# First loads regrouped, and the second pair embedded ahead of the first norm

**Trace summary.** The page is one execution under the profiler, slowest core; times in us unless marked ns, Lnnn a source line. Parts: engine busy times, 40 slices in busy tenths (PEclk is TensorE's granted clock), DMA queues, the critical chain, the costliest instruction groups (busy, mean ns, idle before and its releaser), DMA issues.

```text
span 345.6 us, 9012 instructions
## 1 busy us (share of the span) xinstructions
PE 280.9 (81%) x3260; PEld 227.1 (66%) x3261; DVE 201.6 (58%) x444; ACT 143.4 (42%) x250; POOL 153.7 (44%) x176
## 2 busy tenths in 40 slices
PE   2307967999799969995877549999999999999990
PEld 1103644686477837683665439898989899898960
DVE  5084878388947796678245254564748384755320
ACT  1011643484276527760551305462637354544310
POOL 6026450161533852343260632666736556465602
PEclk9855998999899998998698557999999999999995
DMA  6858110101000010101055761278888686924200
GB/s 176 256 152 277 46 53 1 40 4 31 12 30 13 4 39 2 41 4 40 3 160 124 232 219 12 51 224 254 238 257 249 224 268 207 310 71 138 62 11 19
DMA packets 30414, 39.35 MB, mean 114 GB/s; under 512 B 6599, under 2 KB 19693, under 8 KB 30378
## 3 DMA queue, kind: packets, MB, share of 16 engines
q10 hardware_dynamic: 13598, 18.36, 17.4%
q1 hardware_dynamic: 13708, 15.55, 15.3%
q0 software_dynamic: 3072, 4.97, 5.2%
HBM read 34.82 MB, written 4.46 MB: 114 GB/s over the span
## 4 chain that ended last, share of the span: by engine, by line
PE 68%; DVE 12%; DMA 10%; issue 4%; POOL 2%; ACT 1%; ACTq 1%; POOLq 1%; DVEq 0%
PE SC L1308 21%; PE PV L1731 8%; PE X L1731 8%; DVE smax L1036 6%; DMA pos_sb<-in_pos 4%; DMA id_list<-ids,place 3%; PE SC L1388 3%; PE SC L1543 3%; PE PV L1308 3%; PE PV L1323 2%; PE X L1308 2%; DMA w_emb_hl<-rows_x,idx_early 2%; PE SC L1555 2%; PE SC L1548 2%; PE X L1638 2%
## 5 line engine op out<-in xcount | busy, mean ns | idle before, releaser
L1308 PE MATMUL SC<-w_emb_hl,w_hi 128*128 128x208 f16 x512 | 71.9, 258 | 2.2 <-issue 2.2
L1308 PE MATMUL SC<-w_emb_hl,w_lo 128*128 128x208 f16 x256 | 66.1, 258 | 0.0
L1308 PEld LDWEIGHTS SC<-w_emb_hl,w_hi 128*128 128x128 f16 x512 | 49.1, 100 | 4.2 <-issue 2.6
L873 ACT ACTIVATE w_emb_hl<-SC,b_gate 128x208 f32<-128x208 f32 x64 | 27.7, 432 | 52.9 <-PE SC L1308 50.6
L596 POOL TENSOR_TENSOR pack<-qk,pack 128x256 f16<-128x256 f32 x24 | 15.7, 673 | 56.2 <-ACT pack L749 56.2
L1273 DVE SCALAR_TENSOR_TENSOR w_lo<-w_raw,w_hi 128x1024 f16<-128x1024 f32 x28 | 34.4, 1227 | 9.9 <-ACT w_hi L894 9.8
L1246 DVE SCALAR_TENSOR_TENSOR u<-SC,b_lin,w_emb_hl 128x208 f32<-128x208 f32 x64 | 26.0, 430 | 22.1 <-ACT w_emb_hl L873 22.0
L1731 PE MATMUL PV<-w_raw,u 128*104 128x256 f32 x128 | 38.5, 382 | 0.0
L1731 PE MATMUL X<-w_raw,u 128*104 128x256 f32 x128 | 38.1, 379 | 0.0
L1036 DVE TENSOR_REDUCE smax<-SC 128x8 f32<-128x1024 f32 (+2 forms) x28 | 31.6, 1154 | 4.0 <-PE SC L1423 4.0
L698 POOL DMA_INDIRECT out<-O,idx_out x16 | 25.0, 1565 | 17.1 <-issue 10.4
(11 more groups left out here) (213 smaller groups left out, 596.0 us busy)
## 6 DMA issues: line engine op xcount, KB each, us to landing
w_raw<-in_w ACTq DMA_DIRECT2D x64, 256.0 KB, 4.9
w_raw<-in_w SPq DMA_DIRECT2D x32, 256.0 KB, 6.1
patch_sb<-in_patches SPq DMA_DIRECT2D x4, 303.0 KB, 4.0
rows_h<-h SPq DMA_DIRECT2D x8, 128.0 KB
rows_x<-x_hl SPq DMA_DIRECT2D x8, 128.0 KB
w_emb_hl<-in_w_emb ACTq DMA_DIRECT2D x3, 256.0 KB, 5.1
w_raw<-in_w_qkv SPq DMA_DIRECT2D x1, 768.0 KB, 13.6
h<-in_txt SPq DMA_DIRECT2D x8, 91.0 KB
```

The lines of the kernel that those rows point to most:

```text
L873: act.activation(sigm[:, k % 2, :], up_banks[k % 4][:, TT:2 * TT], ACT.Sigmoid, scale=1 / WS, bias=b1_gate[u][:, k:k + 1]).then_inc(sig_do ...
L1308: ins = pe.matmul(dst, a, b, start=(n == 0), stop=(n == len(terms) - 1))
```

**Timings so far.**

| what | value |
|---|---|
| median of 3 runs | 344.81 us (343.86 to 345.0) |
| the profiled execution's own time | 347.86 us |
| span of the profiled execution | 345.6 us, mean granted clock 0.896 |
| busy, share of the span | PE 81%, DVE 58%, POOL 44%, ACT 42% |
| chain that ended last, by engine | PE 68%, DVE 12%, DMA 10%, issue 4%, others below 3% |
| the positions' load in that chain | 4% of the span |
| moved over the span | 39.35 MB, mean 114 GB/s |

**Reference program.**

```python
def reference(x, txt, ...):              # x (8, 3, 96, 96), txt (8, 128, 256), float32
    tokens = einsum('bnf,df->bnd', patches(x), w) + b        # 36 patches of 768 values
    h = concat([cls_token, tokens]) + pos                    # 37 rows an image
    h = concat([h, txt], axis=1)                             # 165 rows of 256
    Q, K, V = split(layernorm(h) @ W_qkv.T)                  # 16 heads of 16
    p = softmax(causal(rope(Q) @ rope(K).T / 4))
    h = h + (p @ V) @ W_o.T
    n = layernorm(h)
    e = argmax(softmax(n @ router_w + router_b))             # one of 8 experts a token
    a, g = split(n @ w1[e] + b1[e])                          # 1024 each
    return h + (a * sigmoid(g)) @ w2[e] + b2[e]
```

**Modification.** Class token, bias and positions become one array of 128 rows that the host lays out, and go in one load on SP's queue. The text of a pair becomes one array in the token buffer's shape, zeros included, and goes in one load; the zero fills of the token buffers go. The first 192 columns of the constants go in a load of their own, ahead of pair 1's patches, and the others behind them; QKV weights and four small loads move from SP's queue to ACT's. Patches get a second buffer. Pair 1 is embedded right behind pair 0, into a bank of its own, and its additions and moments stand ahead of the rotation of pair 0. The split of the QKV weights is cut in two, the copy of `head_sel` moves from DVE to ACT, the other casts go behind the first norm, and the first group of scores of pair 0 stands ahead of its last turn.

The diff, without the declarations of tiles' arguments and signals:

```diff
_at = 0
-for _name, _n in (("ident", 128), ("ident_x", 128), ("mask_main", MAIN), ("mask_main_x", MAIN), ("mask_t_main_x", MAIN), ("mask_tail", S), ("mask_t_main", S), ("mask_t_tail", TAIL), ("cos", 4 * 8), ("sin", 4 * 8),
+for _name, _n in (("ident", 128), ("cos", 4 * 8), ("sin", 4 * 8), ("ident_x", 128), ("mask_main", MAIN), ("mask_main_x", MAIN),
+                  ("mask_t_main_x", MAIN), ("mask_tail", S), ("mask_t_main", S), ("mask_t_tail", TAIL),
                   ("before", 128), ("head_rows", H), ("expert_m8", E), ("valid", 3), ("pad_place", 3),
...
 NCONST = _at
+NFIRST = COLS["sin"][1]
...
         head_sel = sb("head_sel", [128, H, 128], F16)
-        cls_b_sb = sb("cls_b_sb", [128, D])
-        pos_sb = sb("pos_sb", [128, D])
+        pos_parts = sb("pos_parts", [128, 2, D])
+        pos_sb = pos_parts[:, 0, :]
         wq_h = sb("wq_h", [128, 2, 3 * D], F16)
...
         wq_raw = spare[:, 0:6 * D].rearrange("p (k n) -> p k n", k=2)
+        patch_of = [patch_sb[:, :, :], spare[:, 2 * H * S:2 * H * S + KP * PR].rearrange("p (k n) -> p k n", k=KP)]
         P32 = spare[:, 0:2 * H * S].rearrange("p (u h q) -> p u h q", u=2, h=H)
...
-            return (PV if p else X)[0:PR, 0, 0:D]
+            return (X, SC[1], PV, PV)[p][0:PR, 0, 0:D]
...
             def load_patches(i):
-                sp.wait_ge(emb_ready.sem, emb_ready.before(i))
-                sp.dma_start(patch_sb[:, :, :], patches[bass.ds(i, 1)].rearrange("a p k n -> p (a k) n")
-                             ).then_inc(patches_in.sem, 16)
+                if i > 1:
+                    sp.wait_ge(emb_ready.sem, emb_ready.at(i - 2, 1))
+                sp.dma_start(patch_of[i % 2], patches[bass.ds(i, 1)].rearrange("a p k n -> p (a k) n")
+                             ).then_inc(patches_in[i % 2].sem, 16)
             def load_text(i):
-                for u in range(2):
-                    img = txt[bass.ds(2 * i + u, 1)].rearrange("a t d -> (a t) d")
-                    sp.dma_start(h[i][EMB:128, u, :], img[0:MAIN - EMB, :]).then_inc(txt_in[i].sem, 16)
-                sp.wait_ge(filled.sem, filled.at(0, PAIRS))
-                for u in range(2):
-                    img = txt[bass.ds(2 * i + u, 1)].rearrange("a t d -> (a t) d")
-                    sp.dma_start(h[i][TAILS * u:TAILS * u + TAIL, 2, :], img[MAIN - EMB:TXT, :]).then_inc(txt_in[i].sem, 16)
+                sp.dma_start(h[i][:, :, :], txt[i:i + 1].rearrange("a p t d -> p (a t) d")).then_inc(txt_in[i].sem, 16)
...
             load_text(0)
-            for dst, src, done in ((C[:, :], consts, const_in), (wq_raw[:, :, :], w_qkv, wq_in), (rw_sb[:, :, :], router_w, rw_in),
-                                   (rb_sb[:, :], router_b.broadcast_to((128, E)), rb_in), (wo_sb[:, :, :], w_o, wo_in),
-                                   (b1_all[:, :, :], b1, b1_in)):
-                sp.dma_start(dst, src).then_inc(done.sem, 16)
+            sp.dma_start(pos_parts[:, :, :], pos).then_inc(pos_in.sem, 16)
+            sp.dma_start(C[:, 0:NFIRST], consts[:, 0:NFIRST]).then_inc(first_consts_in.sem, 16)
             load_patches(1)
+            sp.dma_start(C[:, NFIRST:], consts[:, NFIRST:]).then_inc(const_in.sem, 16)
             load_text(1)
...
                 act.dma_start(w_emb_sb[:, 2 * n:2 * n + 2, :], w_emb[:, 2 * n:2 * n + 2, :]).then_inc(emb_w_in[n].sem, 16)
-            for u in range(2):
-                act.dma_start(cls_b_sb[TAILS * u:TAILS * u + 1, :], cls_b[0:1, :]).then_inc(cls_in.sem, 16)
-                act.dma_start(cls_b_sb[TAILS * u + 1:TAILS * u + EMB, :], cls_b[1:2, :].broadcast_to((EMB - 1, D))
-                              ).then_inc(cls_in.sem, 16)
-            for u in range(2):
-                act.dma_start(pos_sb[TAILS * u:TAILS * u + EMB, :], pos).then_inc(pos_in.sem, 16)
+            for dst, src, done in ((wq_raw[:, :, :], w_qkv, wq_in), (rw_sb[:, :, :], router_w, rw_in),
+                                   (rb_sb[:, :], router_b.broadcast_to((128, E)), rb_in), (wo_sb[:, :, :], w_o, wo_in),
+                                   (b1_all[:, :, :], b1, b1_in)):
+                act.dma_start(dst, src).then_inc(done.sem, 16)
             act.wait_ge(wq_in.sem, wq_in.at(0, 1))
-            act.activation(wq_h[:, :, :], wq_raw[:, :, :], ACT.Copy, scale=WS).then_inc(split_h.sem, 1)
-            act.wait_ge(const_ready.sem, const_ready.at(0, 14))
+            for c in range(2):
+                act.activation(wq_h[:, c, :], wq_raw[:, c, :], ACT.Copy, scale=WS).then_inc(split_h.sem, 1)
+            act.wait_ge(const_in.sem, const_in.at(0, 1))
+            act.activation(head_sel[:, :, :], const("head_rows").rearrange("p (h a) -> p h a", a=1
+                                                                           ).broadcast_to((128, H, 128)), ACT.Copy
+                           ).then_inc(heads_ready.sem, 1)
+            act.wait_ge(filled.sem, filled.at(0, 5))
             act.wait_ge(filled_too.sem, filled_too.at(0, 6))
...
             start_signals(dve, "vector")
-            for p in range(PAIRS):
-                dve.memset(h[p][:, 2, :], 0.0).then_inc(filled.sem, 1)
             for dst, value in ((neg_m[:, :, :, :], 0.0), (V32[:, 0], 0.0), (V32[:, 1], 0.0), (OT_tail[:, :, :], 1.0)):
                 dve.memset(dst, value).then_inc(filled.sem, 1)
-            dve.wait_ge(filled.sem, filled.at(0, 7))
+            dve.wait_ge(filled.sem, filled.at(0, 3))
             dve.memset(V32[:, :, :, :, DH:DH + 1].rearrange("p b t h a -> p (b t h) a"), 1.0).then_inc(filled.sem, 1)
-            dve.wait_ge(const_in.sem, const_in.at(0, 1))
             dve.memset(ones[:, :], 1.0).then_inc(const_ready.sem, 1)
-            for dst, name in ((ident, "ident"), (identb, "ident"), (ident_x, "ident_x"), (mask_main, "mask_main"),
-                              (mask_main_x, "mask_main_x"), (mask_t_main_x, "mask_t_main_x"), (mask_tail, "mask_tail"),
-                              (mask_t_main, "mask_t_main"), (mask_t_tail, "mask_t_tail"),
-                              (before, "before"), (base, "list_base"), (ids_f, "id0")):
-                dve.tensor_copy(dst[:, :], const(name)).then_inc(const_ready.sem, 1)
-            dve.tensor_copy(head_sel[:, :, :], const("head_rows").rearrange("p (h a) -> p h a", a=1
-                                                                            ).broadcast_to((128, H, 128))
-                            ).then_inc(const_ready.sem, 1)
+
+            def cast_constants(some):
+                dve.wait_ge(const_in.sem, const_in.at(0, 1))
+                for dst, name in some:
+                    dve.tensor_copy(dst[:, :], const(name)).then_inc(const_ready.sem, 1)
...
                 dve.wait_ge(emb_ready.sem, emb_ready.at(i, 1))
-                dve.wait_ge(txt_in[i].sem, txt_in[i].at(0, 4))
+                dve.wait_ge(txt_in[i].sem, txt_in[i].at(0, 1))
                 for u in range(2):
...
-            dve.wait_ge(pos_in.sem, pos_in.at(0, 2))
-            dve.wait_ge(cls_in.sem, cls_in.at(0, 4))
-            for u in range(2):
-                rows = slice(TAILS * u, TAILS * u + EMB)
-                dve.tensor_tensor(pos_sb[rows, :], pos_sb[rows, :], cls_b_sb[rows, :], ALU.add).then_inc(pos_ready.sem, 1)
-            dve.wait_ge(pos_ready.sem, pos_ready.at(0, 2))
+            dve.wait_ge(pos_in.sem, pos_in.at(0, 1))
+            dve.tensor_tensor(pos_sb[0:PR, :], pos_parts[0:PR, 0, :], pos_parts[0:PR, 1, :], ALU.add).then_inc(pos_ready.sem, 1)
+            dve.wait_ge(pos_ready.sem, pos_ready.at(0, 1))
             embedding(0)
             first_moments(0)
-            dve.wait_ge(split_h.sem, split_h.at(0, 1))
-            dve.scalar_tensor_tensor(out=wq_l[:, :, :], in0=wq_raw[:, :, :], scalar=WS, in1=wq_h[:, :, :],
-                                     op0=ALU.mult, op1=ALU.subtract).then_inc(w_ready.sem, 1)
+
+            def low_weights(c):
+                dve.wait_ge(split_h.sem, split_h.at(0, c + 1))
+                dve.scalar_tensor_tensor(out=wq_l[:, c, :], in0=wq_raw[:, c, :], scalar=WS, in1=wq_h[:, c, :],
+                                         op0=ALU.mult, op1=ALU.subtract).then_inc(w_ready.sem, 1)
+
+            low_weights(0)
             normed(0, h[0], xn, mv, rstd, xn_done, rsqrt1)
+            low_weights(1)
             low_xT(0)
+            embedding(1)
+            first_moments(1)
+            cast_constants(((ident, "ident"), (identb, "ident"), (ident_x, "ident_x"), (mask_main, "mask_main"),
+                            (mask_main_x, "mask_main_x"), (mask_tail, "mask_tail")))
+            for t in range(3):
+                rotary(0, t)
+            cast_constants(((mask_t_main_x, "mask_t_main_x"), (mask_t_main, "mask_t_main"), (mask_t_tail, "mask_t_tail"),
+                            (before, "before"), (base, "list_base"), (ids_f, "id0")))
             dve.wait_ge(rb_in.sem, rb_in.at(0, 1))
             dve.wait_ge(b1_in.sem, b1_in.at(0, 1))
-            for t in range(3):
-                rotary(0, t)
```

(72 more changed lines are left out.)

**Predicted.** Until about 30 us the kernel was taken as bound by its loads and the first norm; 9.5 us from an earlier projection plus 2 ahead of the scores gave 11.5 us less: 333.5 us, between 329.5 and 338.

**Effect.** Faster: a run takes 2.5% less time than it did.

The changed kernel takes 336.56 us (335.59 to 337.53, 4 runs) against 344.34 us (343.39 to 345.0) of before: a ratio of 0.975, with a 95% interval of 0.971 to 0.979, so 7.8 us less. The forecast was 333.5 us, between 329.5 and 338. The profiled spans differ by more, 345.6 against 335.0 us; the profiled execution of before took 347.86 us, 3.5 above its median, and that of after 336.84.

What follows compares the result with a forecast made beforehand.

Steps and rivals of the forecast that it cites:

- Narrow loads, not bandwidth, held the start: First loads: 37-row transfers, not bandwidth, delay the positions to 20.33 us; on 128 rows that tail should vanish.
- Landing times and the start of the projection: Start: text and positions in by about 11 us, weights at 14 to 17, first projection near 20, not 29.88: minus 9.5 us.
- the next bound: After text and positions: 0.77 MB of QKV weights and the remaining constants bound the start, landing at 14 to 17 us.
- Two more microseconds ahead of the scores: Ahead of scores: second embedding (2.60 us) leaves TensorE's path, its additions and moments no longer precede DVE's key copy: 2 us.
- A shift as a block: Attention and experts: unchanged, bound by TensorE and DVE, so they should shift earlier as a block.

**Why the prediction was right, and which steps were wrong.**

The main cause of the 7.8 us is the shape of the first loads, with the extra issues and the wait for zero fills that the narrow ones brought along. With positions and text laid out on 128 rows, and every order of queues and work left as before, the kernel took 336.89 us against 347.0, a ratio of 0.970; with the narrow loads put back into the changed kernel it took 344.77 us against 345.73, a ratio of 0.998. So the wide loads give the gain, and the rest adds none that can be measured, neither on top of them nor without them. The second of these runs is the weaker proof: its small loads stood on SP's queue ahead of the constants, where the changed kernel has them, and not on ACT's queue as before.

- **Narrow loads, not bandwidth, held the start: right.** The prediction laid the late positions to 37-row transfers, not to the amount of bytes. From 16 to 20 us the kernel before moved 24 GB/s at 0.06 of 16 DMA engines, against 328 GB/s from 9 to 15 us. The positions alone in one load of 256 KB landed 5.9 us behind their issue, where 37 KB had taken 14.88. The prediction named the positions first; the text's four loads a pair and its zero fills cost at least as much. Wide positions alone started the first projection at 26.80 us instead of 29.88, wide text as well at 22.71. The Trainium skill, page "DMA: Bandwidth & Descriptors", section "Why a DMA increments its semaphore by 16 and not by 1", says that a load is split over the largest number of engines up to 16 that divides the slowest dimension of both its sides; by that rule it is 1 for 37 rows and 16 for 128. The trace agrees, with one engine's share in the tail. The same page of the Trainium skill gives about 27 GiB/s an engine, some 29 GB/s (section "Specifications"); 24 GB/s were measured.
- **Landing times and the start of the projection: right in time, not in what sets it.** Text and positions were expected by 11 us, QKV weights and constants at 14 to 17 and behind them the projection near 20. The positions were added at 8.96 us (1.9 MB at 320 GB/s from 3 us on give an estimated 9 us, so the 11 was not the sum's own result), the weights' split began at 13.46, and the projection started at 19.87, 10.0 us earlier against 9.5 forecast. But the QKV weights, named as the next bound, were not it: the low half was done at 18.33 us, while the chain runs from the second piece of the embedding weights (9.12 us) through the embedding, the norm and the turn to DVE's last eviction, which ends at 19.73. The hit within half a microsecond is in part luck. And half of the reasoning was of little use to the end: constants off the norm's path, a divided low half and the like started the projection 2.8 us earlier than the wide loads alone did, and of that 1.0 us was left at the first pair's maxima and 0.1 at the fourth's.
- **Two more microseconds ahead of the scores: wrong.** The prediction took 2 us for the second embedding leaving TensorE's path and for its additions and moments no longer standing ahead of DVE's key copy. Measured from the start of the projection to the last maximum of pair 0, the stage grew from 25.8 us to 27.5, and to 27.2 in a second profile. The step left out what the diff also did there: the first group of scores now stands ahead of the last turn, waits for ACT's second eviction of the queries, and so holds the last turn, its evictions and the second maximum. With the last turn put back ahead of the scores the stage took 25.3 us. Of these 2.2 us an estimated 1.4 are the order and 0.8 the granted clock of TensorE, by the second profile of the changed kernel. All else that was regrouped in the stage is then worth about 0.5 us, not 2, since work was moved and not removed: with the turn put back the chain holds the second pair's additions and moments and the casts on DVE, 18.54 to 21.58 us, ahead of the rotation. The embedding's move does gain by itself: with it alone put back into the changed kernel the stage took 1.8 us longer. Which of the other moves takes that back was not measured.
- **A shift as a block: about right.** The maxima of pair 0 came 8.3 us earlier, those of pair 3 9.4, and the median of the times is 7.8 lower. The profile of before ran 3.5 us above its median, and where in the trace that time lies is not known; so the difference of the two spans, 10.6 us, is no measure of the change.
- **The range held, the point was 3.1 us too low**: 11.5 us were forecast and 7.8 came. Of the difference, 3.7 us, the score stage's term (2 forecast, -1.7 measured) is just the size; the projection's half microsecond more and the scatter of later stages nearly cancel.

What stays open is whether the kernel with the last turn put back is faster as a whole: its time, 336.48 us, is within the scatter, and of the 3.4 us that its trace is ahead at the first pair's maxima, 1.8 are gone at the end of the span, where its chain passes through a store of rows that waits behind weight loads.

**What to carry to other kernels.**

Read the DMA share beside the GB/s where an engine waits for loads: a share near one sixteenth with several loads outstanding meant here that one narrow load held the rest, and more bytes on 128 rows landed sooner than fewer on 37. Before an order of work is changed to free an engine, write down for each moved group what it now waits for; here an early group of scores held a turn that, measured from the start of the projection, could have started 1.4 us sooner. A gain at the start has to be followed through every later stage, since an off-path queue (here the row stores behind weight loads) can take the next microseconds.

**What the runs showed of the hardware that was not expected.**

An issue can take long too, and the engine that issues is held by it. With the narrow loads put back into the changed kernel, the issue of the first constants took SP 3.34 us, and in the kernel before three issues took far longer than the usual 0.4 us each, as its timeline from 0 to 46 us shows:

```profile
12.67 4.93 SPq L468 DMA_DIRECT2D h<-in_txt  x2
...
17.64 2.90 SPq L502 DMA_DIRECT2D b_e<-in_b  x2
```

So the first expert's weights, next in SP's program, were issued from 20.59 us on; with positions and text in wide loads and the order as before, from 13.09. Narrow loads are not the only cause of a long issue: the changed kernel loads text and positions in wide ones, and its issues of expert weights from 12.61 us on still took up to 2.55 us each. There the DMA engines were busy to 0.72 (12.6 to 15.16 us), while in the kernel before, from 17.64 to 20.5 us, they were busy to 0.08. TensorE's granted clock differed between two profiles of one and the same kernel, 0.50 against 0.91 from about 37 to 40 us. The stage ended within 0.3 us of the same time, but in the profile with the higher clock it had started later, its projection at 20.49 us instead of 19.87; from the end of ACT's third pack to the last maximum the lower clock took 16.05 us and the higher 15.27.
